# Tile 2's picks are made in pieces inside attention, and groups of three unread bfloat16 products stand among attention's float32 products

**Trace summary.** The page is one execution under the profiler, slowest core; times in us unless marked ns, Lnnn a source line. Parts: engine busy times, 40 slices in busy tenths (PEclk is TensorE's granted clock), DMA queues, the critical chain, the costliest instruction groups (busy, mean ns, idle before and its releaser), DMA issues.

```text
span 6943.5 us, 89815 instructions
## 1 busy us (share of the span) xinstructions
PE 5985.3 (86%) x25104; PEld 4186.5 (60%) x25104; DVE 3253.0 (47%) x14110; ACT 2043.4 (29%) x4406; POOL 4297.7 (62%) x4574
## 2 busy tenths in 40 slices
PE   3698988889898898989889898989989888987877
PEld 2566665565666566566656666666666656665533
DVE  6354452536445253645435264544525354450156
ACT  0132322423232332323233232323223232322332
POOL 2776757667575757757575775757576675757100
PEclk8585756767575766758576675857667585756667
DMA  1211212112111212212121211212121111212000
GB/s 39 78 53 46 53 40 55 44 50 53 42 53 40 55 40 55 53 42 53 40 56 39 55 52 44 53 40 55 40 55 46 48 53 41 53 40 54 15 21 12
DMA packets 165433, 321.89 MB, mean 46 GB/s; under 512 B 82140, under 2 KB 88884, under 8 KB 164718
## 3 DMA queue, kind: packets, MB, share of 16 engines
q0 software_dynamic: 144384, 295.20, 16.2%
q1 hardware_dynamic: 20158, 19.80, 1.0%
q10 hardware_dynamic: 304, 0.07, 0.0%
HBM read 310.17 MB, written 4.61 MB: 45 GB/s over the span
## 4 chain that ended last, share of the span: by engine, by line
PE 57%; DVE 24%; issue 8%; POOL 6%; ACT 4%; DMA 1%; DVEq 0%; ACTq 0%; POOLq 0%; SPq 0%
PE gath L601 8%; PE accu L470 6%; PE dense L460 6%; POOL store L420 6%; PE sims L640 5%; PE accu L646 5%; PE work L529 4%; PE work L633 3%; PE work L628 2%; DVE picks L1203 2%; DVE idxf L1207 2%; DVE picks L1212 2%; DVE ranks L1216 2%; PE work L519 2%; PE dense L461 2%
## 5 line engine op out<-in xcount | busy, mean ns | idle before, releaser
L420 POOL DMA_INDIRECT store<-in,idx_now x4512 | 4281.2, 949 | 2048.2 <-issue 1362.9
L601 PEld LDWEIGHTS gath<-wbd,store 128*128 128x128 f32 (+1 forms) x9024 | 1654.3, 283 | 371.0 <-issue 251.1
L601 PE MATMUL gath<-wbd,store 128*128 128x8 f32 (+1 forms) x9024 | 1646.4, 323 | 179.4 <-DMA store<-in,idx_now 99.2
L470 PE MATMUL accu<-dense_w,store 128*128 128x375 f32 x2048 | 959.1, 555 | 1.8
L843 ACT ACTIVATE past<-dense,edge 128x375 bf16<-128x375 f32 x1024 | 588.5, 575 | 1038.6 <-PE dense L455 1034.5
L460 PE MATMUL dense<-parts_f,hot 128*128 128x375 bf16 x3072 | 780.6, 370 | 67.0 <-ACT dense_w L851 63.8
L460 PEld LDWEIGHTS dense<-parts_f,hot 128*128 128x128 bf16 x3072 | 286.9, 105 | 491.1 <-issue 412.6
L851 ACT ACTIVATE dense_w<-dense 128x375 f32<-128x375 f32 x1024 | 495.2, 484 | 285.4 <-PE dense L461 271.4
L470 PEld LDWEIGHTS accu<-dense_w,store 128*128 128x128 f32 x2048 | 426.4, 223 | 98.4 <-issue 50.8
L646 PEld LDWEIGHTS accu<-shared 125*125 125x125 f32 x1536 | 332.1, 328 | 152.7 <-issue 150.3
L455 PE MATMUL dense<-ranksT,hot 128*128 128x375 bf16 x1008 | 365.9, 363 | 63.4 <-ACT past L843 63.4
(11 more groups left out here) (268 smaller groups left out, 6628.8 us busy)
## 6 DMA issues: line engine op xcount, KB each, us to landing
store<-in,idx_now POOLq DMA_INDIRECT x4512
x_in<-in SPq DMA_DIRECT2D x16, 187.5 KB, 3.1
store<-in SPq DMA_DIRECT2D x1, 2048.0 KB, 8.6
queries_kept<-n3T SPq DMA_DIRECT2D x16, 93.8 KB, 2.5
h_saved<-h SPq DMA_DIRECT2D x16, 93.8 KB
store<-queries_kept SPq DMA_DIRECT2D x16, 93.8 KB, 2.4
store<-h_saved SPq DMA_DIRECT2D x16, 93.8 KB
out<-store SPq DMA_DIRECT2D x16, 93.8 KB
```

What stands on the lines that cost most here:

```text
L420: nc.gpsimd.indirect_dma_start(rows[0:slots, r * PER + i, :], None, kv_table, bass.IndirectOffsetOnAxis(ap=idx_now[0:slots, at:at + 1], ax ...
L470: last = mm(accu[:, 0, 0:S], table[:, h, c, :], dense_w[:, (i - 1) % 2, :], start=(c == 0), stop=(c == CHUNKS - 1))
L601: last = mm(gath[:, 0, at:at + 8], rows[0:slots, r * PER + i, :], wbd[0:slots, t * GATHERS + n, :], start=True, stop=True)
```

**Timings so far.**

| what | before |
|---|---|
| median of 3 runs | 6942.62 us (6940.43 to 6947.43) |
| the profiled execution, and its span | 6945.35 us, 6943.5 us |
| granted TensorE clock, mean over the span | 0.681 |
| TensorE busy (products) | 5985.3 us, 86% |
| GpSimd busy | 4297.7 us, 62% |
| VectorE busy | 3253.0 us, 47% |
| ScalarE busy | 2043.4 us, 29% |

**Computes.**

```python
q = (x @ Wq).reshape(b, n, HEADS, DIM) * DIM ** (-0.5)
scores, idx = top_k(sim, 16)            # per half key, 64 keys
final_scores, pk_idx = top_k(score, 16) # of 16 x 16 pairs
final_indices = take_along_axis(index, pk_idx)
final_scores = softmax(final_scores)
k = einsum('bnhk,bnhkd->bnhd', final_scores, keys_table[ind])
v = einsum('bnhk,bnhkd->bnhd', final_scores, values_table[ind])
sim = where(causal, einsum('bihd,bjhd->bhij', q, k), neg)
out = einsum('bhij,bjhd->bhid', softmax(sim), v) @ Wo
```

**Modification.** The similarities of a tile are copied from their banks by ScalarE, and VectorE picks from the copy. Picking is now a Python generator with 18 stops; tile 2's runs piece by piece inside attention, two pieces after each head. The groups of tile 0 are taken with the others, by fills that are dealt out anew. Before each half row of the value products, each query, score and mix product of attention stand three bfloat16 products of 128x375 into a bank that nobody reads. The ranks are turned, and the dense inputs made, inside the gradient's program. The core of the diff:

```diff
-FILL_TURN = ((0, 1), (0, 1))
-FILL_GRADIENT = ((3, 1), (1, 1), (0, 1), (3, 1), (1, 0), (1, 0))
-FILL_PREPARE = ((1, 1), (1, 0), (1, 1), (1, 0), (2, 1), (1, 1), (1, 0), (1, 1), (2, 1))
-FILL_PICKS = (((19, 5), (4, 1)), ((18, 5), (4, 1)))
-FILL_LAST = (45, 12)
-assert all(sum(f[k] for f in FILL_TURN + FILL_GRADIENT + FILL_PREPARE + FILL_PICKS[0] + FILL_PICKS[1]) == (STEPS + 1, 2 * GROUPS)[k] for k in range(2))
+STEADY = 3
+FILL_TURN = ((0, 3), (0, 2))
+FILL_GRADIENT = ((0, 2), (3, 2), (2, 1), (2, 1), (2, 2))
+FILL_PREPARE = ((1, 1), (1, 1), (1, 1), (1, 1), (2, 1), (1, 1), (2, 1), (1, 1), (2, 1))
+FILL_PICKS = (((18, 6), (4, 1)),) * 2
+FILL_LAST = (44, 14)
+FILLS = FILL_TURN + FILL_GRADIENT + FILL_PREPARE + sum(FILL_PICKS, ())
+assert sum(f[0] for f in FILLS) == STEPS + 1 and sum(f[1] for f in FILLS) == NT * GROUPS
...
-        places = sims[0:P, 0, 0:H * K].bitcast(U32).rearrange("p (h k) -> p h k", k=K)
-        codes = sims[0:P, 0, 128:128 + 2 * HD * K].bitcast(U32).rearrange("p (h a r) -> p h a r", h=HD, a=2)
+        place_banks = (sims[0:P, 0], sims[0:P, 0], dense[0:P, 1])
...
-            def attention(b, turned_picks):
+            def attention(b, turned_picks, following):
                 pe.wait_ge(s["kv_done"], b * (2 * NT) + 2 * NT + 1)
                 pe.wait_ge(s["acc_done"], b * HD + HD)
                 picks_taken(turned_picks)
+
+                def steady(n):
+                    for _ in range(n):
+                        mm(gath[:, 0, 0:S], hot[:, 0, :], ranksT[:, 0, :], start=True, stop=True)
+
                 for j in range(NT):
                     if j >= 1:
                         pe.wait_ge(s["vo_done"], b * NT + j)
                     for h in range(H):
+                        if h % 4 == 0:
+                            steady(STEADY)
                         last = mm(work[0:P, 0, h * D:(h + 1) * D], kvT[D:128, h, tile(j)], wo_s[D:128, h, :],
                                   start=True, stop=True)
                     last.then_inc(s["vo_mm"], 1)
                 pe.wait_ge(s["vo_done"], b * NT + NT)
+
                 def queries(h):
+                    steady(STEADY)
                     mm(work[0:D, 0, 0:S], wq_s[:, h], n2T_now[:], start=True, stop=True).then_inc(s["q_mm"], 1)
 
                 def scores(h):
                     pe.wait_ge(s["q_done"], b * H + h + 1)
                     if h >= 1:
                         pe.wait_ge(s["s_masked"], b * H + h)
+                    steady(STEADY)
                     for i, dst in enumerate((sims[0:P, 0, 0:P], sims[0:P, 0, P:S], sims[0:P, 1, 0:S])):
                         last = mm(dst, qT[:, h % 2, tile(i)], kvT[0:D, h, 0:(i + 1) * P], start=True, stop=True)
                     last.then_inc(s["s_mm"], 1)
 
                 def mix(h):
                     pe.wait_ge(s["pT_done"], b * H + h + 1)
+                    steady(STEADY)
                     for c, (i, j, at) in enumerate(PAIRS):
                         last = mm(accu[0:P, 0, i * D:(i + 1) * D], pT[:, c // 3, at:at + P], vo[:, j, h * D:(h + 1) * D],
                                   start=(h == 0 and c == 0), stop=(h == H - 1 and c == 5), skip_group_check=True)
                     return last
 
                 queries(0)
+                if following:
+                    pe.wait_ge(s["sim_kept"], b * NT + 2 * NT)
                 scores(0)
...
-            def gradient(b, turned_picks, fills=()):
-                fills = iter(fills)
+            def gradient(b, following):
+                fills = iter(FILL_GRADIENT if following else ())
 
                 def between():
                     fill(b + 1, *next(fills, (0, 0)))
 
-                between()
+                if following:
+                    turn_ranks(b + 1)
+                    fill(b + 1, *FILL_TURN[0])
                 pe.wait_ge(s["ml_n"], b + 1)
-                picks_taken(turned_picks)
                 turned(sims[:, 1], s["nTm_mm"])
-                between()
+                if following:
+                    pair_scores(b + 1)
+                    fill(b + 1, *FILL_TURN[1])
...
-                attention(b, b * NT + (NT + 2))
                 similarities(b + 1, 2)
-                take_first(b + 1)
-                fill(b + 1, *FILL_TURN[0])
+                attention(b, b * NT + (NT + 2), True)
                 turn_picks(b + 1, 2)
-                dense_inputs(b + 1)
-                gradient(b, b * NT + 2 * NT, FILL_GRADIENT)
+                gradient(b, True)
...
+            def keep_similarities(b, t):
+                act.wait_ge(s["sim_mm"], b * NT + t + 1)
+                nc.scalar.copy(rest.rearrange("p g k -> p (g k)"), sims[0:P].rearrange("p c k -> p (c k)")).then_inc(s["sim_kept"], 1)
 
...
+                    if h == H - 2 and soften_next is not None:
+                        soften(*soften_next)
...
+                places = place_banks[t][:, 0:H * K].bitcast(U32).rearrange("p (h k) -> p h k", k=K)
+                codes = place_banks[t][:, 128:128 + 2 * HD * K].bitcast(U32).rearrange("p (h a r) -> p h a r", h=HD, a=2)
+
+                dve.wait_ge(s["sim_kept"], n)
 
                 for g in range(2 * H):
-                    last = v.max(s16[:, g, 0:8], sim[:, g, :])
+                    last = v.max(s16[:, g, 0:8], rest[:, g, :])
                 last.then_inc(s["pick_step"], 1)
                 at_step(1)
+                yield
                 for g in range(2 * H):
-                    v.max_index(i16[:, g, 0:8], s16[:, g, 0:8], sim[:, g, :])
-                    last = v.match_replace(rest[:, g, :], s16[:, g, 0:8], sim[:, g, :], LOWEST)
+                    if g == H:
+                        yield
+                    v.max_index(i16[:, g, 0:8], s16[:, g, 0:8], rest[:, g, :])
+                    last = v.match_replace(rest[:, g, :], s16[:, g, 0:8], rest[:, g, :], LOWEST)
                 last.then_inc(s["sim_read"], 1)
+                yield
...
-            def attention(b):
+            def attention(b, picking=iter(())):
                 def softmax_max(h):
                     n = b * H + h + 1
                     dve.wait_ge(s["s_mm"], n)
...
                     last.then_inc(s["s_max"], 1)
 
                 softmax_max(0)
+                next(picking, None)
                 for h in range(H):
                     n = b * H + h + 1
                     dve.wait_ge(s["s_exp"], n)
...
                     last.then_inc(s["s_norm"], 1)
                     if h + 1 < H:
                         softmax_max(h + 1)
+                    next(picking, None)
+                    next(picking, None)
...
+                def finish_picks():
+                    next(picking, None)
+                    spread_weights(b + 1, 2)
+                    subtract_logs(b + 1)
+
+                normalise(h2, b + 1, s["ml_stats"], s["ml_var"], s["ml_std"], s["ml_inv"], s["ml_n"],
+                          finish_picks if picking is not None else None)
+                if picking is not None:
+                    low_part(b + 1)
...
             with nc.vector.Fori(0, B - 1) as b:
                 prepare(b + 1)
                 for t in range(2):
-                    pick_rows(b + 1, t)
-                attention(b)
-                for t in range(2):
+                    for _ in pick_rows(b + 1, t):
+                        pass
                     spread_weights(b + 1, t)
-                pick_rows(b + 1, 2)
-                spread_weights(b + 1, 2)
-                dense_inputs(b + 1)
-                gradient(b)
+                picking = pick_rows(b + 1, 2)
+                attention(b, picking)
+                gradient(b, picking)
```

More of the change, by code:

```diff
@@ L242, in tower @@
         dense = bank("dense", 2)
-        places = sims[0:P, 0, 0:H * K].bitcast(U32).rearrange("p (h k) -> p h k", k=K)
-        codes = sims[0:P, 0, 128:128 + 2 * HD * K].bitcast(U32).rearrange("p (h a r) -> p h a r", h=HD, a=2)
+        place_banks = (sims[0:P, 0], sims[0:P, 0], dense[0:P, 1])
         names = """loaded_first loaded fold_mm fold_done prep tapd x_in tok_mm tok_act tok_sq conv h0_done ln_stats
             ln_var ln_std ln_inv ln_n nT_mm nT_done ml_stats ml_var ml_std ml_inv ml_n nTm_mm nTm_done qk_mm
-            v_done rope_a rope_b rope_done ret_mm ret_done mix_mm h1_done sim_mm sim_read fdiff fexp fsum
+            v_done rope_a rope_b rope_done ret_mm ret_done mix_mm h1_done sim_mm sim_kept sim_read fdiff fexp fsum
             frec wgt_done tw_mm wT_done next_ready idx_taken wbd_done kept freed kv_done vo_mm vo_done q_mm
@@ L473, in dense_step, with turn_ranks @@
                         last.then_inc(s["acc_mm"], 1)
-            def dense_inputs(b):
+            def turn_ranks(b):
                 for h in range(HD):
@@ L480, in dense_inputs, with pair_scores @@
                 last.then_inc(s["rank_mm"], 1)
-                fill(b, *FILL_TURN[1])
+            def pair_scores(b):
                 pe.wait_ge(s["rank_done"], b + 1)
@@ L567, in similarities @@
                 else:
```

(122 more changed lines are left out.)

**Predicted.** Attention was taken as bound by TensorE at the lower clock, with GpSimd as a floor. 399 - 60 + 14 + 25 = 378 us a batch, less some 5, gives 373; 15 times 26 us less is 6550 us, range 6400 to 6760.

**After the run.** Change in run time: +2.5%.

The changed kernel takes 7115.32 us (7111.2 to 7126.34) against 6941.52 us for the kernel before on the same chip: 1.0249 times as long, 95% interval 1.0238 to 1.0261, or 174 us more. In the middle of the program a turn of the loop grew from 399.3 to 409.6 us.

A forecast was written before the change was run, and what follows sets the result against it.

The forecast's parts named there:

- the floor that GpSimd sets: Per batch: 282 gathers take 353 us, the ring holds 90 us of them during 98 us attention; about 361 us.
- forecast gain of 26 us a batch: Whole batch: expected to fall from 399 to 373 us, fifteen times over, giving 6550 us.
- The 60 us stretch: After attention, VectorE picks tile 2 for 50 of 60.5 us; forecast to go, its twelve groups returning as 19 to 38 us.
- The sum by stretches: Per batch: 399 - 60 + 14 + 25 = 378 us, less some 5 us hidden by turning ranks in the gradient's chain.
- the forecast 373: Whole batch: expected 373 us, against 399 us before.
- The likely case: In attention the added products lift TensorE's clock: attention about 98 us, a batch 378 us less some 5 us.
- The price of the products: In attention: nine added products a head at no more than 0.37 us each; heads 11.6 us at 0.50, about 5.8 fully raised.
- The size of attention: Attention, 84 us before: about 98 us with the clock up, 115 us without.
- VectorE's load: In attention: 50 us of picking on top of eight heads of 3.1 us, at least 75 us of VectorE.
- The slower case: Products fail to lift the clock: attention 115 us, twelve groups at 3.2 us, 408 us a batch, about 7070 us; slower 0.10.

**Why the prediction was wrong.**

The kernel was forecast to fall from 6942 to 6550 us and rose to 7115 us.

**The main cause.** GpSimd gathers table rows into a ring of nine groups of eight transfers, and a group's places come free when TensorE takes it. A batch of the changed kernel takes GpSimd's 357 us of gathers plus the stretch in which the ring is full and TensorE, inside attention, frees nothing: 357 + 52.7 us, which are the measured 409.6 us within rounding. The change lengthened attention from 84.0 to 107.4 us, and that stretch with it. With the ring cut from nine to six groups, and TensorE's instructions unchanged, the changed kernel took 7598 us in place of 7115, 30 us more a batch, which is what the 24 missing places are worth at 1.25 us each. Without the added products and with five groups taken between attention's heads, the kernel took 6602 us; with those groups taken after attention, the same work took 6918 us. Over the program GpSimd's waits for free places grew by 151 of the 176 us by which the profiled span grew.

**The step that failed: the floor that GpSimd sets.** The forecast put it at "about 361 us": 353 us of gathers, and attention's 98 us less the 90 us that the ring holds. But places stay taken for longer than attention lasts. In the changed kernel 28.6 us pass between GpSimd's first transfer for the next batch and attention's first product, since TensorE still has dense steps to do and tile 1 to turn, and another 6.9 us pass from attention's end to the first free place. With attention at the forecast 98 us that is 28.6 + 98 + 6.9 - 90 = 43.5 us, and 357 + 43.5 = 400 us a batch: no gain at all over the 399 us before. This one omission holds the whole forecast gain of 26 us a batch.

**What bounds the kernel.** The forecast added up what TensorE and VectorE need, and for the kernel before it was right that they set the time: GpSimd has 6% of the chain of work that ended last and no piece of it in ten turns in the middle, and its wait of 42.9 us for places is what the others' 399 us left over. But the ring lay close behind. With attention at 84.0 us, and the two short stretches as in the changed kernel, it allowed no turn under 28.6 + 84.0 + 6.9 - 90 + 357 = 386.5 us, which is an estimate. The 23.4 us that the change added to attention bring this to 409.9 us, and 409.6 us was measured. The 60 us stretch of picking did go, and VectorE's share of the chain fell from 24% to 13%; but part of it came back as waits for landing transfers, 364 us in place of 99 us. The sum by stretches added TensorE's savings as though its next rows were always there. With the five groups taken inside attention GpSimd's share of the chain fell to 14% and a turn took 374 us, close to the forecast 373; as that kernel has no added products and its attention stays at the lower clock, this is chance and not a confirmation.

**The clock.** The likely case had attention with the clock up. It was at 0.50 for all but some 5 us at its start and 14 us in its heads, of 107 us, and the mean over its last 100 us was 0.57 to 0.61 in every turn. The timeline of TensorE in the changed kernel shows the clock by the same score products:

```profile
2227.03 2.87 PE L649 MATMUL sims<-kvT,parts_f 64*125 64x125 f32 x6
...
2244.22 1.53 PE L649 MATMUL sims<-kvT,parts_f 64*125 64x125 f32 x6
...
2251.44 0.56 PE L675 MATMUL work<-ident,dense_w 125*125 125x125 f32 x3 [2.50 <-DVE dense_w L1319]
...
2253.29 2.87 PE L649 MATMUL sims<-kvT,parts_f 64*125 64x125 f32 x6
```

Scores take 2.87 us, then 1.53 us for some 14 us, then 2.87 us again, right after TensorE had waited 2.5 us for VectorE's normalised probabilities. VectorE was late because it was picking: it was busy 24.75 of the last 30.5 us. With only the products added to the kernel before, TensorE did not wait so early, and the clock stayed up nearly to the end of attention, 0.88 over its last 32 us. So the two halves of the change seem to hinder each other; that the wait itself brought the clock down is argued from these two traces and not shown alone. The products alone made the kernel 75 us slower; the change without the products made it some 30 us faster; both together made it 174 us slower. The price of the products was right: 1.05 to 1.1 us for three at the low clock against 0.37 us each, and heads of 11.06 us at the low clock and 5.84 us at the higher one, where the forecast had 11.6 and 5.8.

**The size of attention.** Forecast 98 us with the clock up (the forecast does not show its working for this) and 115 us without, measured 107.4 us, between the two. Without the products it is 94.4 us. VectorE's load was estimated well: about 70 us busy in the heads of the changed kernel, against "at least 75 us".

**The slower case.** It was named, with nearly the right time (7070 us), and its condition nearly came true: the clock stayed low for most of attention. But its sum has another cause, attention of 115 us and twelve groups at the low clock in TensorE's own time. The ring of six groups puts that aside: TensorE's instructions are the same there, and the kernel takes 483 us more. That 408 us a batch stood so near to the measured 409.6 us is luck.

**What to carry to other kernels.**

Where a producer runs ahead of a consumer through a ring, compare the ring not with one stage but with the whole time from the producer's first item to the first place that comes free; if that is longer, the excess is added to the producer's own time in every turn, and work saved elsewhere comes back as waits. The producer need not be on the critical chain for this to matter: here it was not, before the change, and it had an estimated 13 us a turn to spare. Freeing a few places inside the long stage was worth 316 us, while laying 50 us a turn of VectorE's picking into attention, with all else of the change but the products, was worth some 30 us, because the ring then bound. The products that are there only to raise the clock did not pay in any run: the clock came up late in their stage, or was lost again after the engine had waited for another one.

**What was not expected of the hardware.**

Float32 products alone left TensorE at the lower level though they kept it busy throughout: 42.00 of 42.00 us in attention before, at a granted clock of 0.50, which is 1.2 GHz. The Trainium skill (TensorE: Matmul & The Clock Gate, Part 1) tells of the same two levels, 1.2 and 2.4 GHz, and that matmul activity brings the higher one. The trace agrees on the levels, but the busy float32 stretch stayed at the lower. In the kernel before, a run of ninety small float32 products, begun at the higher level right behind dense steps with their bfloat16 products, even fell to the lower one without a pause of TensorE (columns: stretch, us, busy PE, PEld, DVE, ACT, POOL; granted clock, DMA share, GB/s):

```profile
2342.00:2348.00 6.00, 6.00 (x48) 6.00 (x46) 0.00 (x0) 0.00 (x0) 4.74 (x5) 0.85 0.22 57
2348.00:2354.00 6.00, 6.00 (x30) 6.00 (x30) 0.00 (x0) 0.00 (x0) 4.06 (x5) 0.50 0.16 41
```

With three bfloat16 products before each group of float32 ones the clock did rise, but some 50 us into attention in the run with the products alone (0.62, then 0.88), and in the changed kernel it fell again after 14 us, right behind a wait of 2.5 us. In the run with the products alone it fell right behind a wait of 2.3 us. What it answers to was not measured.
